# Output projection of an attention begun in its own tail, three of four terms, with the bias added there

### Which function is being tuned?

```python
    x = x + _L1_attn_ref(_layernorm(x, axis=-1), ...)
    x = x + _L1_xattn_ref(x, ctx_512, ...)
    x = x + _L1_ffn_ref(_layernorm(x, axis=-1), ...)

def _L1_attn_ref(x, W_qkv, b_qkv, W_out, b_out, w_sur, b_sur, threshold):
    importance = jax.nn.sigmoid(jnp.einsum('btc,c->bt', x, w_sur) + b_sur)
    spikes = (importance > threshold).astype(x.dtype)
    spike_mask = spikes[:, None, :, None]
    ...
    dist = jnp.arccosh(jnp.maximum(neg_inner, 1.0 + 1e-07))
    scores = -dist ** 2 / np.sqrt(D)
    scores = jnp.where(causal[None, None], scores, -jnp.inf)
    attn = jax.nn.softmax(scores, axis=-1) * spike_mask
    y = jnp.einsum('bhij,bhjd->bhid', attn, v)
    y = y.transpose(0, 2, 1, 3).reshape(Bx, Tx, Cx)
    return y @ W_out + b_out

def _L1_xattn_ref(xx, ee, ln1_g, ln1_b, ...):
    x = _ln(xx, ln1_g, ln1_b)
    x = x + _mha(x, x, ..., causal=True)      # begins with _ln(x, lnx_g, lnx_b) and _ln(y, lny_g, lny_b)
    ...
```

### Which lines change?

Three of the four terms of every output product (those of groups 0 to 2, twelve products of 16) are issued by TensorE within the last steps of stage Da, into PSUM banks 0 to 3, and the last term follows in stage Do. The fillers in the last four steps of Da go away. POOL adds the output bias to x at the end of its own program in Da and no longer at the beginning of Do, so the join waits for the product alone. In Do the turns use banks 4 and 5, the fillers bank 6, and their counts go from 24 and 14 to 26 and 18.

```diff
-    last_products = hyperbolic_attention(e, fp6_linear(e, standard_attention(e)))
+    join_heads, spike = hyperbolic_attention(e, fp6_linear(e, standard_attention(e)))
...
 def twice_normed(e, join_heads, spike, gain, turns):
...
         @block.tensor
         def _(pe):
-            for t, (pairs, _f) in enumerate(jobs):
-                for k, (lhsT, rhs) in enumerate(pairs):
-                    last = pe.matmul(psum[:, 4 + t, 0:C], lhsT, rhs, start=(k == 0), stop=(k == len(pairs) - 1))
-                last.then_inc(joined, 1)
+            for t in range(QT):
+                join_heads(pe, t, HG - 1).then_inc(joined, 1)
             for h in range(2):
-                e.keep_running(pe, (24, 14)[h], 3)
+                e.keep_running(pe, (26, 18)[h], 6)
                 pe.wait_ge(normed, 2 * h + 2)
                 for k in range(KT):
                     for t in HALVES[h]:
                         c = k * N + t % 2 * P
-                        last = pe.transpose(psum[:, h, c:c + P], xh[:, t, k * P:(k + 1) * P], ident[:, :])
+                        last = pe.transpose(psum[:, 4 + h, c:c + P], xh[:, t, k * P:(k + 1) * P], ident[:, :])
                 last.then_inc(turned, 1)
-            e.keep_running(pe, 9, 3)
+            e.keep_running(pe, 9, 6)
...
         @block.gpsimd
         def _(pool):
-            for t in range(QT):
-                pool.tensor_tensor(x[:, t, :], x[:, t, :], row, ALU.add).then_inc(prepared, 1)
...
             def join(t):
                 dve.wait_ge(joined, t + 1)
-                dve.wait_ge(prepared, t + 1)
-                jobs[t][1](dve, psum[:, 4 + t, 0:C]).then_inc(added, 1)
+                dve.scalar_tensor_tensor(x[:, t, :], psum[:, t, 0:C], spike[:, t:t + 1], x[:, t, :],
+                                         ALU.mult, ALU.add).then_inc(added, 1)
                 dve.wait_ge(added, t + 1)
                 return dve.bn_stats(stats[:, t, :], x[:, t, :])
...
+    EARLY = [(t, k) for t in range(QT) for k in range(HG - 1)]
+
+    def join_heads(pe, t, k):
+        return pe.matmul(psum[:, t, 0:C], e.yT[:, k, t * P:(t + 1) * P], e.wDo[:, k, :], start=(k == 0), stop=(k == HG - 1),
+                         skip_group_check=True)
...
+            next_products = {NU + 3: EARLY[0:3], NU + 4: EARLY[3:5], NU + 5: EARLY[5:7], NU + 6: EARLY[7:]}
             score(0)
             for i in range(-2, NU + 8):
...
-                if i >= NU + 4:
-                    e.keep_running(pe, 3, 3)
+                if i == NU + 3:
+                    pe.wait_ge(over, heads_by[NU - 1])
+                    pe.wait_ge(divided, HG - 1)
+                for t, k in next_products.get(i, ()):
+                    join_heads(pe, t, k)
...
+            for t in range(QT):
+                pool.tensor_tensor(x[:, t, :], x[:, t, :], e.R["L1_attn_b_out"], ALU.add)
```

More of the change, by code:

```diff
@@ L1389, in batch @@
     landmark_attention(e)
-    last_products = hyperbolic_attention(e, fp6_linear(e, standard_attention(e)))
+    join_heads, spike = hyperbolic_attention(e, fp6_linear(e, standard_attention(e)))
     a1 = "L1_xattn_a1_"
-    twice_normed(e, last_products, (R["L1_xattn_ln1_g"], R["L1_xattn_ln1_b"]),
+    twice_normed(e, join_heads, spike, (R["L1_xattn_ln1_g"], R["L1_xattn_ln1_b"]),
                  [(xT, Ccol[a1 + "lnx_g"], Ccol[a1 + "lnx_b"]), (yT2, Ccol[a1 + "lny_g"], Ccol[a1 + "lny_b"])])
@@ L1422, in load_mlp, with twice_normed @@
     eng.dma_start(e.w_li3[:, :, :], e.dram[f"L1_xattn_a{i}_li3_w"].rearrange("(k p) n -> p k n", p=P)).then_inc(e.mlp_loaded, 16)
-def twice_normed(e, first, gain, turns):
+def twice_normed(e, join_heads, spike, gain, turns):
     nc, psum, ident, x, xh, xa = e.nc, e.psum, e.ident, e.x, e.xh, e.xa
     stats, mv, eps_var, rstd = e.stats, e.mv, e.eps_var, e.rstd
-    jobs, row, _none = first
     N = 2 * P
     HALVES = ((0, 1), (2, 3))
-    with stage(nc, "Do", "prepared", "joined", "added", "dc", "var_ready", "rstd_ready", "normed", "turned") as (
-            block, prepared, joined, added, dc, var_ready, rstd_ready, normed, turned):
+    with stage(nc, "Do", "joined", "added", "dc", "var_ready", "rstd_ready", "normed", "turned") as (
+            block, joined, added, dc, var_ready, rstd_ready, normed, turned):
         @block.tensor
         def _(pe):
-            for t, (pairs, _f) in enumerate(jobs):
-                for k, (lhsT, rhs) in enumerate(pairs):
-                    last = pe.matmul(psum[:, 4 + t, 0:C], lhsT, rhs, start=(k == 0), stop=(k == len(pairs) - 1))
-                last.then_inc(joined, 1)
+            for t in range(QT):
+                join_heads(pe, t, HG - 1).then_inc(joined, 1)
             for h in range(2):
-                e.keep_running(pe, (24, 14)[h], 3)
+                e.keep_running(pe, (26, 18)[h], 6)
                 pe.wait_ge(normed, 2 * h + 2)
@@ L1455, in _ @@
                     for k in range(KT):
-                        act.activation(target[:, k, h * N:(h + 1) * N], psum[:, h, k * N:(k + 1) * N], ACT.Identity,
+                        act.activation(target[:, k, h * N:(h + 1) * N], psum[:, 4 + h, k * N:(k + 1) * N], ACT.Identity,
                                        bias=b_[:, k:k + 1], scale=g[:, k:k + 1])
@@ L2472, in _ @@
                     add_root(i - 1)
[L2475 to L2482, removed]
+            for t in range(QT):
+                pool.tensor_tensor(x[:, t, :], x[:, t, :], e.R["L1_attn_b_out"], ALU.add)
+    return join_heads, spike
 NTL, TL = B * T * 2 // 256 + NE - 1, 256
```

### What did one profiled run look like?

How to read it: one execution, slowest core, us unless ns; L and a number is a source line. 1 busy time by engine, 2 the same in 40 slices (tenths; PEclk the granted TensorE clock), 3 DMA queues, 4 the chain that set the end, 5 groups by cost and what they waited for, 6 DMA issues and landing times. The chain is left out here.

```text
span 4051.7 us, 56156 instructions
## 1 busy us (share of the span) xinstructions
PE 3359.0 (83%) x21550; PEld 1837.2 (45%) x21550; DVE 2079.9 (51%) x4231; ACT 1633.4 (40%) x2349; POOL 919.6 (23%) x961
## 2 busy tenths in 40 slices
PE   6887788988887788988887888988876888947997
PEld 4325545254334535254234543263254452436886
DVE  5655665634655665634746555535656556430111
ACT  3353833333445642433437542433538333411221
POOL 1202822011105522012116420012018220140111
PEclk9998799999997898999997998999997999958998
DMA  4102012011202022011220121012120121134554
GB/s 116 55 13 78 1 45 89 20 38 45 59 24 55 1 49 84 20 43 40 59 69 11 32 71 51 19 24 60 38 78 1 45 72 37 35 126 159 172 180 150
DMA packets 227190, 239.73 MB, mean 59 GB/s; under 512 B 95542, under 2 KB 193956, under 8 KB 224612
## 3 DMA queue, kind: packets, MB, share of 16 engines
q1 hardware_dynamic: 219552, 215.73, 18.3%
q10 hardware_dynamic: 3620, 10.07, 0.7%
q0 software_dynamic: 3744, 10.26, 0.7%
HBM read 167.24 MB, written 68.76 MB: 58 GB/s over the span
## 5 line engine op out<-in xcount | busy, mean ns | idle before, releaser
L867 ACT ACTIVATE prob<-psum 128x1024 f32<-128x1024 f32 x384 | 372.2, 1021 | 509.0 <-PE psum L785 509.0
L1235 ACT ACTIVATE prob<-psum 128x1024 f32<-128x1024 f32 (+3 forms) x384 | 331.6, 914 | 363.8 <-PE psum L1136 363.8
L913 DVE TENSOR_REDUCE scr<-psum 128x1 f32<-128x512 f32 x576 | 369.0, 685 | 195.9 <-PE psum L772 192.1
L1275 DVE TENSOR_REDUCE stats<-psum 128x1 f32<-128x512 f32 (+3 forms) x576 | 331.9, 619 | 140.9 <-PE psum L1124 137.7
L782 PE MATMUL psum<-stack 32*128 32x512 f32 x1536 | 226.5, 660 | 15.2 <-ACT prob L867 10.4
L398 PE MATMUL psum<-ident 128*128 128x128 f32 x1704 | 213.5, 280 | 0.0
L398 PEld LDWEIGHTS psum<-ident 128*128 128x128 f32 x1704 | 203.7, 195 | 14.9 <-issue 13.8
L1124 PE MATMUL psum<-stack 96*128 96x512 bf16 (+3 forms) x576 | 181.8, 364 | 31.5 <-DVE stats L1275 31.1
L815 PE MATMUL psum<-prob,ones_f 128*32 128x512 f32 x1536 | 202.1, 594 | 0.0
L1151 PE MATMUL psum<-prob,vbig 128*32 128x512 f32 (+3 forms) x1536 | 189.4, 566 | 4.2 <-ACT prob L1235 4.2
L2832 PE MATMUL psum<-xgT,ew 128*128 128x256 f32 x736 | 167.8, 387 | 18.0 <-DVE xgT L2880 18.0
(11 more groups left out here) (483 smaller groups left out, 6495.9 us busy)
## 6 DMA issues: line engine op xcount, KB each, us to landing
ew<-in_L_ffn_W SPq DMA_DIRECT2D x46, 1024.0 KB, 7.8
stack<-q_terms SPq DMA_DIRECT2D x144, 128.0 KB, 2.5
w_mlp<-in_L_xattn_a_li_w SPq DMA_DIRECT2D x16, 1024.0 KB, 6.2
q_terms<-parts SPq DMA_DIRECT2D x96, 128.0 KB, 2.2
stack<-k_terms SPq DMA_DIRECT2D x72, 128.0 KB, 2.9
stack<-k_terms SPq DMA_DIRECT2D x36, 256.0 KB, 4.4
w_mlp<-a_terms SPq DMA_DIRECT2D x36, 256.0 KB, 4.7
a_keys<-stack SPq DMA_DIRECT2D x4, 2048.0 KB, 6.3
```

The costliest lines, as they stand in the source:

```text
L867: act.activation(prob[:, i % 4, :, :], psum[:, 2 * p:2 * p + 2, :], ACT.Exp, scale=scale).then_inc(exped, 1)
L913: dve.tensor_reduce(found[:, c:c + 1], ring(i), AX.X, ALU.max).then_inc(freed, 1)
L1235: act.activation(prob[:, i % 4, :, q0:T], psum[:, 2 * p:2 * p + 2, q0:T], ACT.Exp, scale=scale).then_inc(exped, 1)
L1275: dve.tensor_reduce(found[:, c:c + 1], ring(i)[:, 0:keys_of(t)], AX.X, ALU.max).then_inc(freed, 1)
```

### How fast was the old version?

| | us |
|---|---|
| median of 3 runs | 4048.33 (4047.57 to 4056.62) |
| the profiled execution, own time | 4053.46 |
| its span in the profile | 4051.7 |
| PE busy | 3359.0 (83%) |
| DVE busy | 2079.9 (51%) |
| ACT busy | 1633.4 (40%) |
| POOL busy | 919.6 (23%) |

### Did it help?

Run time stayed within half a per cent, down by 0.38%.

| | kernel before | kernel after |
|---|---|---|
| median of 7 runs, us | 4052.22 (4047.26 to 4057.63) | 4034.81 (4032.74 to 4044.84) |
| ratio, with its 95% interval | | 0.9962 (0.9949 to 0.9974) |
| span of the profiled execution, us | 4051.7 | 4043.0 |

The change makes the kernel faster by 0.38%, about 15 us (10 to 21 by the interval). The prediction, 4050.5 us in a range of 4041 to 4058, missed it. The profiled execution of the kernel after was the slowest of its seven, so the two traces are compared stage by stage and not by their spans.

The account below looks back on a forecast made before the run. TensorE was taken to end the tail last and VectorE to set the normalising stage's end. Per batch 1.7 - 2.0 + 0.9 = +0.6 us, four times +2.5 us; predicted 4050.5 us, range 4041 to 4058.

Parts of the forecast that it names:

- Step 1: Start of the normalising stage: first join needs two records, not eight; second join comes 1.8 us after stage start, 2.0 sooner.
- Step 2: Attention's tail: three products delay the last weighing by 0.9 us, ten product records replace twelve fillers; TensorE ends 1.7 us later.
- Step 3: Normalising stage, between the two turns: fillers go from 28 to 36 records, delaying the second turn and all behind by 0.9 us.
- Step 4: Sum per batch at the seam: 1.7 - 2.0 + 0.9 = +0.6 us, four times +2.5 us; clock expected to stay.
- The strongest other side: Tail absorbs the early products, extra fillers cost nothing: all 2.0 us kept, 8 us, to 4040 us; faster by over 0.3%: 0.06.

### Why was the prediction wrong?

**The main cause of the measured gain.** It is not the early products, but the semaphore that the change dropped beside them, the one that had counted the bias adds on POOL. That took one barrier out of every batch and four instructions out of POOL's program in the loop over the batches. POOL then comes round the loop's branch in 0.2 us, where it had needed 2.2 to 3.3 us with three instruction packets of 8 KB in the gap, and VectorE's wait for POOL's roots in the first norm shrinks from 0.4 to 1.5 us to 0.3 us. The kernel before with that one semaphore merged into another, its work and order untouched, took 4038.48 us, a ratio of 0.9962 (0.9949 to 0.9975); the whole change measured 0.9962. The change with its early products taken out again measured 0.9968 (0.9956 to 0.9979). Going the other way, the changed kernel with four idle memsets more on POOL fell back to 0.999 (0.9976 to 1.0004). The Trainium skill, page "Runtime: NRT & Kernel Launch", section "Instruction fetch mechanics", states that a taken branch to a target that the engine no longer holds must fetch its page before it goes on. The trace agrees as far as the dear branch goes, with three packets in its gap of 2.2 to 3.3 us; they have ended 0.8 to 2.0 us before the gap does, and that rest is not explained by any run.

**What it is worth, piece by piece.** The beginning of a batch (the stage behind the loop's branch, from VectorE's first instruction to its first of the next stage) took 20.4, 20.5 and 22.2 us in batches 2 to 4 and takes 18.8, 6.7 us less in all. The barrier gives 4 x 0.4 = 1.6 us. The seam (from VectorE's last masked copy in the attention's tail to its first instruction of the cross attention, with the normalising stage between) gives 2.1 us. Against them stand 2.3 us once: behind the loop all engines now wait for POOL, 2.4 us between two of its semaphore instructions. That is 8.1 us net of about 15 (10 to 21). The rest was not isolated, and single traces of executions that differ by 10 us among themselves can't settle it. In these two traces 5.1 us lie where the halved clock falls: the first products of the second cross attention, right behind the first MLP stage, took 5.37 us in batches 2 to 4 before and 3.67 us after, so that from VectorE's first instruction of the MLP stage to its first of the next passed 57.1 us and then 55.4. Windows of the trace, before in batch 2, from 0.6 us into those products on (us, busy time and count of PE, PEld, DVE, ACT and POOL, granted clock, DMA share, GB/s):

```profile
1567.90:1573.80 5.90, 5.90 (x17) 2.06 (x15) 0.00 (x0) 2.33 (x4) 0.00 (x0) 0.71 0.97 215
```

and after, with the MLP stage ahead of them:

```profile
1522.37:1577.74 55.37, 51.23 (x275) 43.03 (x275) 22.23 (x62) 18.45 (x32) 19.58 (x22) 1.00 0.34 121
```

But these 1.7 us for a batch came and went: of four batches, three had them in the kernel before, none in the kernel after, two in the kernel before with its semaphore merged, and none in the changed kernel with four memsets more, which was slow all the same. So they are not a fixed part of the gain.

**Step 1, the joins: right.** The prediction had the second join 2.0 us nearer to the start of the normalising stage, since one product is left of four. It came 3.73 us after the stage's first product and comes 1.57 us after it, 2.16 us less. That the bias adds on POOL ended no wait was also right, but the semaphore that counted them was overlooked.

**Step 2, the cost in the tail: right in kind, a little small.** It was put at 1.7 us: 0.9 us as three products delay the last weighing, and the rest as ten product records stand at the end where twelve fillers stood. TensorE ended 2.0 us later, and the term that was too small is the first: the last weighing started 0.85 us behind the one before it and now starts 2.07 us behind it, 1.2 us later. So tail and joins nearly cancel: with the other parts of the change in place, the early products took the seam from 33.88 to 33.74 us, 0.14 us for each batch (batch 1 of the changed kernel's trace, at 34.02 us, gained nothing), at most 0.6 us of 4035. The other 0.45 us of the seam are no work of theirs (see what stays open).

**Step 3, the fillers between the turns: wrong.** Eight records more were held to delay the second turn by 0.9 us. Instead the second turn now waits 0.43 us for VectorE. The first turn had started only when its own fillers ran out, 1.5 us behind its input; now it starts on its input. The next fillers begin that much earlier against VectorE and have room for eight more. Putting the counts back to 24 and 14 left the seam at 33.74 us and the time at 4036.22. The error was to move the first turn, and the fillers behind it, by VectorE's gain alone, when it hung on TensorE's own row of products and fillers: that took 12.34 us from the stage's first product and now takes 7.77.

**Step 4, the sum: wrong by what it left out.** This is the step that failed. It stopped at the seam and put every other stage at no change, +0.6 us for a batch in all (four times that is 2.4 us, not the 2.5 written; the slip is without weight). With the seam's true 0.59 us it would have given about 4046 to 4050 us, still short by most of the gain. That a dropped name in a list of semaphores changes the barriers of a later stage and the fetches of an engine at the loop's branch was in none of its terms. What the runs showed in its place is that dropped semaphore, which alone gives the ratio 0.9962. The strongest other side that it named, the 2.0 us of the joins kept in full, did not happen.

**What stays open.** The normalising stage also ends 0.45 us sooner in all kernels that have the bias add in the tail, because VectorE's arrival at its second barrier, 0.4 us late before, is prompt. The kernel before with the semaphore merged did not have that, so it goes with another part of the change, such as VectorE's four waits fewer; it was not tested. Nor was it tested which lengths of POOL's program besides these two give a cheap or a dear branch, or why the shorter one makes POOL late behind the loop. Of the gain, about 7 us are placed in no stage for certain. And the kernel with one semaphore merged has none of the seam's 2.1 us and still the same ratio as the whole change; the intervals, 10 us wide, do not resolve so little.

### What carries over to other kernels?

In a kernel with a hardware loop, compare each engine's step from the closing branch to its next instruction, and the packets of the instruction queues, before and after a change, even for engines with nothing to do: four instructions on POOL were worth more here than twelve matmuls moved under a wait. Count the barriers too, as a semaphore more or fewer can split or join ranges in a stage that the change never touches. And when a small change gives several times what its own place can give, take the intended part out again before crediting it: here one such run showed that it had carried next to none of the gain.

### What was not expected of the hardware?

- The way round the loop cost POOL 2.2 to 3.5 us or 0.2 us, depending on four instructions in a program of 420 recorded ones for each batch. The other engines' steps, at 0.2 to 0.6 us, did not differ. With the four instructions fewer, POOL is late by 2.4 us once, behind the loop.
- The loss behind a late POOL is larger than the wait. Before, in batch 3, the clock was at 0.50, the lower level of 1.2 GHz, over the first 5.6 us of the beginning, after TensorE had stood idle for 4.5 us at the loop's end. It was still halved for part of the next 4.2 us; after, in the matching stretch, it was nearly full. Windows before (columns as above), and after:

```profile
1785.20:1790.80 5.60, 4.68 (x20) 4.02 (x21) 4.83 (x21) 2.85 (x3) 1.52 (x2) 0.50 0.04 9
1790.80:1795.00 4.20, 4.20 (x10) 2.30 (x10) 1.99 (x14) 0.59 (x1) 1.64 (x1) 0.69 0.00 0
```

```profile
1788.70:1793.90 5.20, 4.71 (x20) 4.00 (x21) 4.54 (x20) 2.88 (x3) 1.51 (x2) 0.50 0.02 6
1793.90:1798.10 4.20, 4.20 (x14) 2.39 (x13) 3.09 (x17) 0.59 (x1) 1.64 (x1) 0.99 0.00 0
```

  The products of this stage took 11.84 us and 10.56 us. A delay of 0.4 to 0.5 us at the first norm thus became 1.7 us at the end of the stage. It isn't quite a rule: over all nine kernels the products took 11.1 to 12.4 us in the twelve passes with a late POOL and 10.5 to 10.8 us in thirteen of the fifteen with a prompt one, but 11.7 and 11.8 us in the other two.
